# A fused attention and mixture-of-experts layer: the TensorE order at the two borders of the experts and at the end of the kernel

## The diff under test

At the entry VectorE splits the first w1 tile ahead of copying the first transposed rows, and TensorE does three of the five sums rounds of block 7 ahead of the transposes of the first gathered rows and two behind them. At the exit the wait for VectorE's last copy of the experts (`y_copied`) moves from the end of the experts to just ahead of the next use of `aux`, and the scores of unit 129 are made ahead of the maxima of that slot. In the last block the sums rounds stand ahead of the contexts of the same key tiles, with the round over `psum` first; VectorE waits for the last contexts of their own, between inverting and scaling the first half.

```diff
--- before.py
+++ after.py
@@ -929,8 +929,8 @@
                 last.then_inc(y_copied, 1)
 
             def experts():
+                split_w1(0)
                 slots_transposed(0)
-                split_w1(0)
                 split_w1(1)
                 for i in range(NTILES):
                     if i < NTILES - 1:
@@ -1022,6 +1022,8 @@
                 here = slice(half * QC // 2, (half + 1) * QC // 2)
                 dve.reciprocal(sums_sb[:, here], mx[:, here]).then_inc(last_inverted, 1)
                 dve.wait_ge(last_inverted, half + 1)
+                if half == 0:
+                    dve.wait_ge(context_added, NBLOCKS * KT)
                 dve.tensor_tensor(ctxn[:, here], cx[:, here], sums_sb[:, here], ALU.mult).then_inc(last_scaled, 1)
             for half in range(2):
                 dve.wait_ge(last_out_ready, half + 1)
@@ -1110,6 +1112,8 @@
                 pe.wait_ge(pool_added, ADDS[(b + 1) * BLOCK - 1])
                 pe.wait_ge(probs_ready, (b + 1) * BLOCK)
                 for kt in range(added(b) - 1, KT):
+                    if b == EXPERTS_AT // BLOCK - 1 and kt == KT - 2:
+                        slots_in(0)
                     last = sums_of(b, kt, aux, kt == added(b) - 1, kt == KT - 1)
                     if b == EXPERTS_AT // BLOCK - 1 and kt == added(b) - 1:
                         last.then_inc(psum_read, 1)
@@ -1169,8 +1173,19 @@
             def add_contexts(u):
 
                 b = u // BLOCK
+                kts = (u % BLOCK // 2 - 1, u % BLOCK // 2)
+                if u == UNITS - 1:
+                    pe.wait_ge(pool_added, ADDS[UNITS - 1])
+                    sums_of(b, 0, mx, False, False)
                 pe.wait_ge(probs_ready, u + 1)
-                for kt in (u % BLOCK // 2 - 1, u % BLOCK // 2):
+                if b == NBLOCKS - 1 and kts[0] >= added(b):
+                    if kts[0] == added(b):
+                        pe.wait_ge(max_done, NC * UNITS)
+                    for kt in kts:
+                        last = sums_of(b, kt, mx, kt == added(b), kt == KT - 1)
+                    if u == UNITS - 1:
+                        last.then_inc(sums_ready, 1)
+                for kt in kts:
                     if kt == 0 and b > 0:
                         pe.wait_ge(context_copied, b)
                     for h in range(GROUP):
@@ -1179,13 +1194,6 @@
                                          probs[:, unit % PROBS, h % 2 * QC:(h % 2 + 1) * QC],
                                          start=(kt == 0), stop=(kt == KT - 1))
                     last.then_inc(context_added, 1)
-                    if b == NBLOCKS - 1 and kt >= added(b):
-                        if kt == added(b):
-                            pe.wait_ge(max_done, NC * UNITS)
-                        last = sums_of(b, kt, mx, kt == added(b), False)
-                if u == UNITS - 1:
-                    pe.wait_ge(pool_added, ADDS[UNITS - 1])
-                    sums_of(b, 0, mx, False, True).then_inc(sums_ready, 1)
 
             def maxima(m):
 
@@ -1212,7 +1220,7 @@
 
                 if u % 4 == 1 and u > 4 and u != EXPERTS_AT + 1:
                     add_contexts(u - 2)
-                if u + LEAD < UNITS and u % 4 == 1:
+                if u + LEAD < UNITS and u % 4 == 1 and u != EXPERTS_AT + 1:
                     maxima(u + LEAD)
                 if u >= 0 and u != EXPERTS_AT:
                     scores(u, 0)
@@ -1220,8 +1228,10 @@
                     maxima(u + LEAD)
                 if u >= 0 and u != EXPERTS_AT:
                     scores(u, 1)
-                if u + LEAD < UNITS and u % 4 in (0, 3):
+                if u + LEAD < UNITS and (u % 4 in (0, 3) or u == EXPERTS_AT + 1):
                     maxima(u + LEAD)
+                if u == EXPERTS_AT + 1:
+                    pe.wait_ge(y_copied, NTILES)
                 if aux_in_slot(u):
                     fill(aux_in_slot(u))
                 if u < 0:
@@ -1268,7 +1278,6 @@
 
                 add_contexts(EXPERTS_AT - 1)
                 pe.wait_ge(max_done, NC * (EXPERTS_AT + LEAD))
-                slots_in(0)
                 fill(("sums", EXPERTS_AT // BLOCK - 1, 0))
                 hidden(0)
                 pe.wait_ge(aux_read, AUX_BEFORE["sums", EXPERTS_AT // BLOCK - 1, 0] + 1)
@@ -1283,7 +1292,6 @@
                         scores(EXPERTS_AT, 0)
                         scores(EXPERTS_AT, 1)
                     slots_out(i)
-                pe.wait_ge(y_copied, NTILES)
 
             pe.wait_ge(wq_made, 2)
             pe.wait_ge(cq_low, 1)
```

## What the kernel has to compute

```python
xn = layernorm(x)                       # x: 4 x 1024 tokens x 128
# attention: 8 heads of 128+32 columns, keys and queries through latents of 32
scores = einsum('bhsd,bhtd->bhst', q, k) * scale
attn = softmax(scores, axis=-1)
o = einsum('bhst,bhtd->bhsd', attn, v_c) @ W_O + b_O
# experts: 8 experts of width 512, each token goes to its best 2
top_w, top_idx = top_k(xn @ gate_w, 2);  top_w = softmax(top_w)
h = gelu(einsum('td,edf->tef', xn, w1) + b1)
y = einsum('tef,efd->ted', h, w2) + b2
out = x + o + einsum('ted,te->td', y, combine)
```

## The kernel as it stood

| what | before |
|---|---|
| median of 3 runs | 816.19 us (815.84 to 816.51) |
| the profiled execution's own time | 816.76 us |
| its span in the trace | 815.0 us |
| TensorE matmul busy | 772.4 us, 95% of the span |
| VectorE busy | 550.9 us, 68% |
| ScalarE busy | 406.9 us, 50% |
| GpSimd busy | 587.8 us, 72% |
| TensorE's mean granted clock | 0.979 of full speed |

### Profiler output for the unedited kernel

The page is one execution under the profiler, slowest core; times in us unless marked ns, Lnnn a source line. Parts: engine busy times, 40 slices in busy tenths (PEclk is TensorE's granted clock), DMA queues, the critical chain, the costliest instruction groups (busy, mean ns, idle before and its releaser), DMA issues.

```text
span 815.0 us, 12726 instructions
## 1 busy us (share of the span) xinstructions
PE 772.4 (95%) x4284; PEld 512.2 (63%) x4284; DVE 550.9 (68%) x1121; ACT 406.9 (50%) x606; POOL 587.8 (72%) x362
## 2 busy tenths in 40 slices
PE   6877889999999999998999999999999999999996
PEld 5544545656556565654998989856556666666543
DVE  5889985766657676755787878767666676766303
ACT  3451445555555555654344434455555655555561
POOL 2470258999999999994455454569879898797980
PEclk9896999999999999999999999999999999999998
DMA  9930000111111111114687777622302121000120
GB/s 253 186 109 2 1 1 28 38 44 47 54 35 48 37 45 43 46 36 123 182 221 211 213 218 212 167 37 40 57 11 42 27 41 28 15 15 2 41 66 27
DMA packets 62968, 62.12 MB, mean 76 GB/s; under 512 B 10551, under 2 KB 47287, under 8 KB 62871
## 3 DMA queue, kind: packets, MB, share of 16 engines
q1 hardware_dynamic: 48504, 43.54, 21.5%
q0 software_dynamic: 5696, 13.58, 6.6%
q10 hardware_dynamic: 8704, 4.20, 1.8%
HBM read 41.89 MB, written 18.88 MB: 75 GB/s over the span
## 4 chain that ended last, share of the span: by engine, by line
PE 56%; POOL 28%; issue 7%; DVE 4%; ACT 2%; DMA 2%; SPq 0%; POOLq 0%; DVEq 0%; ACTq 0%
POOL psum L483 20%; PE ps L1204 8%; PE ps L1164 8%; PE ps L1178 8%; PE ps L1255 7%; PE ps L1165 7%; POOL x_sorted L499 7%; PE ps L1245 7%; PE ps L1124 3%; DVE mcol L985 2%; ACT probs L649 2%; PE ps L1056 1%; PE ps L1088 1%; PE ps L1236 1%; PE ps L1264 1%
## 5 line engine op out<-in xcount | busy, mean ns | idle before, releaser
L989 DVE TENSOR_REDUCE mcol<-ps 128x1 f32<-128x512 f32 x468 | 301.5, 686 | 164.1 <-PE ps L1204 163.4
L649 ACT ACTIVATE probs<-ps 128x1024 f32<-128x1024 f32 x256 | 258.7, 1027 | 237.9 <-PE ps L1165 221.4
L483 POOL TENSOR_TENSOR psum<-psum,probs 128x1024 f32<-128x1024 f32 x134 | 318.6, 2439 | 17.4 <-DVE slot_of L830 16.5
L1164 PE MATMUL ps<-q_hh,k_lh 128*128 128x512 f32 x512 | 209.3, 409 | 1.1 <-ACT probs L649 1.1
L1165 PE MATMUL ps<-q_l,k_h 67*128 67x512 f32 x512 | 204.3, 399 | 0.0
L1204 PE MATMUL ps<-k_lh,q_hh 128*128 128x512 f32 x512 | 177.2, 426 | 14.5 <-DVE mcol L985 6.2
L1204 PEld LDWEIGHTS ps<-k_lh,q_hh 128*128 128x128 f32 x512 | 93.4, 195 | 94.2 <-issue 68.5
L508 POOL DMA_INDIRECT y_of_tokens<-y_out,dst_of x78 | 75.3, 965 | 80.0 <-DVE y_out L927 68.1
L483 POOL TENSOR_TENSOR psum<-probs 128x1024 f32<-128x1024 f32 x32 | 77.9, 2446 | 66.8 <-ACT probs L649 35.8
L1164 PEld LDWEIGHTS ps<-q_hh,k_lh 128*128 128x128 f32 x512 | 98.0, 191 | 43.8 <-issue 14.7
L1178 PE MATMUL ps<-probs,ckv 128*32 128x512 f32 x1024 | 123.5, 598 | 1.6 <-ACT probs L649 1.6
(11 more groups left out here) (144 smaller groups left out, 601.4 us busy)
## 6 DMA issues: line engine op xcount, KB each, us to landing
w_t<-w SPq DMA_DIRECT2D x39, 258.5 KB, 2.8
w_t<-w SPq DMA_DIRECT2D x39, 256.0 KB
x_sorted<-zero_row SPq DMA_DIRECT2D x1, 5070.0 KB, 33.2
xg<-x_sorted SPq DMA_DIRECT2D x39, 130.0 KB
stage<-x_normalised ACTq DMA_DIRECT2D x32, 128.0 KB, 2.2
acc<-y_of_tokens POOLq DMA_DIRECT2D x8, 512.0 KB, 5.9
packed_w<-reciprocals SPq DMA_DIRECT2D x15, 256.0 KB
acc<-x SPq DMA_DIRECT2D x4, 512.0 KB, 6.9
```

Of the source, the lines that this page charges most:

```text
L483: pool.tensor_tensor(psum[:, pair, :], before, probs[:, u % PROBS, :], ALU.add).then_inc(pool_added, 1)
L649: act.activation(probs[:, u % PROBS, :], sc[u % 2], ACT.Exp, scale=SCALE).then_inc(probs_ready, 1)
L989: dve.reduce_max(into[:, c:c + 1], mx[:, c * QC:(c + 1) * QC], AX.X).then_inc(max_done, 1)
L1164: pe.matmul(sc[u % 2][:, here], k_lh[:, at:at + P], q_hh[:, q, :], start=True, stop=False)
```

## A guess before measuring

TensorE, busy 95% of the span, was taken to bound the kernel where the change acts. Entry 2.6, exit 1.8 and end 2.0 us sum to 6.4 us, so 809.8 us, 8 times in 10 between 808.3 and 812.3.

## Timing with the edit

The kernel now needs 1.0% less time.

The changed kernel took 809.32 us, the median of 4 runs (807.32 to 810.42), where the kernel before, run beside it, took 816.35 us: the ratio is 0.990, with a 95% interval of 0.987 to 0.993. The executions of one kernel lie some microseconds apart, so medians and ratios give a gain between 7.0 and 8.4 us.

A forecast was written before the change was run, and what follows sets the result against it.

The forecast's parts named there:

- Entry, forecast 2.6 us: Entry to the experts: three sums rounds fill TensorE's 2.66 us idle wait for gathered rows; experts start about 2.6 us earlier.
- Exit, waits, forecast 1.3 us: Exit of the experts: the 0.70 us output-copy wait leaves the path, unit 129's scores fill the 0.64 us maxima wait; 1.3 us.
- Exit, clock, forecast 0.5 us: Exit of the experts: the stretch of 0.63 us matmuls, instead of about 0.40, may become shorter; 0.5 us.
- End, forecast 2.0 us: Last block: first reciprocal starts two rounds earlier, about 1.8 us; psum round moves ahead of the last probs, 0.2 us more.
- The rival that the first tiles' waits for weights eat the entry's gain, that the low clock grows, and that the last scaling still ends with the contexts: Entry, exit and end: savings lost, 816 us, no change; chance 0.04 for within 0.2%.

## Review

### Why the direction was right and the size too small

**The main cause.** TensorE's own program order made it wait, and the change put work that was ready into those waits; TensorE then also kept its full clock at the exit and at the end. With the entry alone changed the kernel took 813.27 us, with the exit alone 813.79 us, both beside 816.46 us, and with the end alone 814.48 us beside the same 816.46 us. The three differences, 3.19, 2.67 and 1.98 us, add up to 7.8 us; the full change gained 7.0 us in its first runs (809.32 beside 816.35 us) and 8.0 us in the second (808.78 beside 816.74 us). The sum is a rough one: the ratios of the same runs (0.9949, 0.9950 and 0.9965) would give 4.2, 4.1 and 2.9 us, each uncertain by about 2 us. The stages of the profiles, below, are the closer measure. The prediction was 809.8 us, 6.4 us below 816.19 us, with a range from 808.3 to 812.3 us. The two medians of the change lie in that range; the first paired ratio, 0.990 (0.987 to 0.993), puts the time at 807.8 us (0.9897 times 816.19), half a microsecond below it. The step that failed is the clock, in two terms of the sum. At the exit it was put at 0.5 us and gave about 1.65 us; at the end it was put at nothing, and the last matmuls took 0.51 us less. The order of the work and the waits were forecast rightly.

**Entry, forecast 2.6 us: right.** The step was that three sums rounds fit the 2.66 us in which TensorE waited for the first gathered rows. From ScalarE's copy of the last contexts to the first hidden matmul it was 7.36 us before and 4.66 us after, 2.70 us less, and 4.72 us with the entry alone. Profiles with the old entry have it between 6.98 and 7.36 us. The weights did not take it back: the experts took 142.5 to 143.8 us in all eight profiles, changed or not. The Trainium skill (PSUM — Partial Sum Buffer, Engine vs sequencer instructions) says that matmuls start and complete in program order. The trace agrees: five sums rounds whose data was ready stood idle for 2.66 us behind two transposes that waited for a DMA.

**Exit, waits, forecast 1.3 us: right.** TensorE waited 0.70 us for VectorE's last output copy and 0.64 us for the reduction of the maxima; both waits are gone from the trace, 1.34 us.

**Exit, clock, forecast 0.5 us: mis-sized, it was about 1.65 us.** The prediction saw the stretch of 0.63 us matmuls and took it for something that might become shorter. It vanished. From the first scores of unit 128 to the bias matmul of block 9 it was 15.05 us before and 12.06 us after, 2.99 us less, of which 1.34 us are the waits and the other 1.65 us are put down to the clock. Counted directly it is nearly that: seven matmuls start 0.38 to 0.43 us apart instead of 0.23 us, and the pair of maxima ahead of them takes 1.09 us to the next start instead of 0.85 us, about 1.5 us together. Before, the granted clock was 0.57 of full speed from 532 to 536 us (it has two levels, 1.2 and 2.4 GHz), right after 6 us in which TensorE was busy 4.66 us; after, it was busy 5.97 us of those 6 and the clock stayed at 1.00. With the exit alone changed the same stage took 12.05 us, and with only the entry changed 14.85 us and only the end 14.93 us, so the clock follows the two waits and not the position in time. The time with the exit alone changed bears this out: 2.67 us less by the medians and 2.2 us or more by the ratio (0.995, 0.993 to 0.997), where the waits are 1.34 us. The Trainium skill (TensorE: Matmul & The Clock Gate, What's actually happening) says that a monitor sets the engine's clock by how busy it has lately been. These windows agree with that; here it was two waits under a microsecond that came before the fall. Moving the wait for the output copy alone gave 12.78 us for the stage and 813.92 us for the kernel, beside 816.46 us; which of the two waits matters is open, as told below.

**End, forecast 2.0 us: the order right, the clock left out.** The first reciprocal started 4.07 us after the last scores matmul instead of 6.08 us, 2.01 us sooner, as forecast from two rounds and the round over psum. The forecast took everything behind for unchanged. The last four projection matmuls took 0.71 us instead of 1.22 us, a further 0.51 us less, in the full change, in its repeat and with the end alone, and the stage to the end of the span took 11.89 us instead of 14.46 us, 2.57 us less (14.13 to 14.46 us in all profiles with the old order). Kernels that kept the old order at the end took 0.91 to 1.22 us for those matmuls. Against those the gain is 0.20 to 0.51 us, so that 0.51 us is its upper end. TensorE does the same contexts and sums in both orders, but in the new one it is still adding contexts while VectorE inverts, and so it idles for 0.71 us ahead of the first half of the projection instead of 2.43 us. That this shorter idle time keeps the clock up is argued: it fits all eight profiles, but no run changed the idle time alone.

**What stood against it.** The rival that the first tiles' waits for weights eat the entry's gain, that the low clock grows, and that the last scaling still ends with the contexts, 816 us in sum, came true in none of its parts. What did take time was in no part of the prediction: the first profile of the change had the experts begin with 2.37 us of delay, because the clock was granted at 0.91 instead of 1.00 from 120 to 140 us and lower from 60 to 100 us too. TensorE's instructions are the same there, and the repeated change had 1.00 from 120 to 140 us; it is spread between executions, which alone runs to some 9 us in the 44 runs of the kernel before beside the experiments (812.38 to 821.82 us).

**What stays open.** With only the order of the scores and maxima changed at the exit, the profile showed the stage at 12.79 us and the full clock, but the median was 816.00 us beside 816.74 us, 0.7 us and not 2.3 us. Whether the low clock comes back there in most executions was not seen, so it is open whether the two waits are needed together or the wait for the output copy is enough. With only that wait moved the ratio was 0.997 (0.994 to 0.999), a gain of 0.5 to 4.7 us, which is too wide to decide between its 0.7 us alone and the 2.3 us of the stage. That the early clock loss is chance rests on few profiles: of two of the change, one has it and one has not, and the last contexts before the experts are late as well, at 379.39 us, in the kernel with only the order at the exit changed.

### What to carry to other kernels

When an engine runs in program order, look at each stage border for a wait with ready, independent work behind it: here 2.66 us of waiting for a DMA took three rounds of sums at no cost. Put the work that a chain on another engine needs (the sums ahead of a reciprocal) before the work that it needs later. Where matmuls behind short waits are slow in the trace, count the stretch as part of the price of the waits: here 1.34 us of waits cost 2.99 us. To price parts of a change that move 2 us in a kernel whose runs lie further apart than that, cut the span at marks common to all kernels and compare the stages.

### What the runs showed that was not expected

- Two waits of 0.70 and 0.64 us, in a stretch where TensorE was busy 4.66 of 6 us, were followed by some 4 us at 0.57 of the full clock. With either wait filled, the profile shows no fall of the clock; with the wait for the copy moved the median fell too (813.92 us beside 816.46 us), with only the order changed it hardly did (816.00 us beside 816.74 us). The four microseconds behind the waits in the windows view, of the kernel with only the wait moved and of the one with only the order changed:

```profile
533.00:537.00 4.00, 4.00 (x19) 3.20 (x18) 2.90 (x6) 3.08 (x4) 0.88 (x2) 1.00 0.07 23
```

```profile
533.00:537.00 4.00, 4.00 (x17) 2.65 (x17) 3.53 (x7) 2.76 (x4) 0.94 (x1) 1.00 0.10 33
```

- The same instructions of TensorE, with the same data, reached the experts between 377.4 and 380.3 us in eight profiles. The two latest, at 379.9 and 380.3 us, had a granted clock of 0.91 from 120 to 140 us, the other six 1.00.
